# An fp32 attention and mixture-of-experts kernel: idle TensorE products in two waits, positions placed earlier, and another order of the end stage

### Which function is being tuned?

```python
# x: (2, 1024, 128); 16 heads of width 8; 32 experts, 4 chosen of each token; one shared expert
x = x + layernorm(attention(layernorm(x)))
def ffn(x):                                   # x here: layernorm of the sum above, xf: (2048, 128)
    shared = (silu(xf @ sg) * (xf @ su)) @ sd
    ...                                       # scores by group and expert, top_idx and gates of 4 experts
    pos = cumsum(onehot, axis=0)[arange(N * K), flat_e] - 1      # place of each choice in its expert
    keep = pos < capacity
    buf = zeros((E + 1, capacity, d)).at[e_s, p_s].set(xf[tok])[:E]
    h = silu(einsum('ecd,edh->ech', buf, wg)) * einsum('ecd,edh->ech', buf, wu)
    out_e = einsum('ech,ehd->ecd', h, wd)
    contrib = out_e[flat_e, minimum(pos, capacity - 1)] * (flat_g * keep)[:, None]
    return shared + zeros_like(xf).at[tok].add(contrib)
x = x + layernorm(ffn(layernorm(x)))
```

### What does the change do?

After the last part's score, TensorE runs eight idle products (identity by 512 columns of `xfT`, into a bank that nothing reads) and then the last part's positions, ahead of the second shared chunk; 22 idle products follow behind that chunk. VectorE places the last part before the first shared chunk's product, and ScalarE copies the last part's `xfT` and rows before the first chunk's silus. At the end TensorE runs 12 idle products before the sums; VectorE adds both pairs of rows of a chunk, TensorE adds two operands instead of three, the steps of the chunks are reordered on VectorE, `mv` and `std` become per-chunk, and one square root is taken ahead of the wait for the last shared products.

```diff
--- before.py
+++ after.py
@@ -294,6 +294,7 @@
         y_sent = [sem(f"y_sent{r}") for r in range(XR)]
         back_loaded = [sem(f"back_loaded{c}") for c in range(CHUNKS)]
         first_pair = sem("first_pair")
+        second_pair = sem("second_pair")
         sum_psum = sem("sum_psum")
         mv2_ready = sem("mv2_ready")
         std2_ready = sem("std2_ready")
@@ -601,7 +602,6 @@
 
             routing_root(0, PARTS[LAST][1])
             routing_root(1, 2 * PARTS[LAST][1])
-            shared_silus(0)
             act.wait_ge(xfT_psum, LAST + 1)
             sc.copy(xfT[:, PARTS[LAST][0] * P:], banks[:, bank_of(LAST), 0:PARTS[LAST][1] * P]).then_inc(xfT_ready, 1)
             act.wait_ge(xf_ready, LAST + 1)
@@ -609,6 +609,7 @@
             for t in range(PARTS[LAST][0], TILES):
                 last = sc.copy(rows[:, t % CT, :, 0:D], xf[:, t % CT:t % CT + 1, :].broadcast_to([P, TOPK, D]))
             last.then_inc(last_rows_built, 1)
+            shared_silus(0)
             gate(LAST)
             shared_silus(1)
             shared_out(0)
@@ -641,11 +642,12 @@
             pair(EPAIRS - 1, 1, more=False)
             shared_silus(2)
             shared_silus(3)
+            sc.activation(std[:, 0:CT], rstds[:, 0, :], ACT.Sqrt)
             act.wait_ge(late_psum, CHUNKS - EARLY)
 
             for c in range(CHUNKS):
                 act.wait_ge(mv2_ready, c + 1)
-                sc.activation(std[:, 0:CT], mv[:, :, 1], ACT.Sqrt, bias=eps_s[:, 0:1]).then_inc(std2_ready, 1)
+                sc.activation(stds[:, c, :], mvs[:, c, :, 1], ACT.Sqrt, bias=eps_s[:, 0:1]).then_inc(std2_ready, 1)
                 act.wait_ge(rstd2_ready, c + 1)
                 for t in range(CT):
                     last = sc.activation(fin[:, c, t, :], banks[:, SUM_BANKS[c], t * D:(t + 1) * D], ACT.Identity,
@@ -681,10 +683,10 @@
                                      wqkv[:, P + GROUPS * HD:], start=True, stop=True)
                 last.then_inc(qkv_psum, 1)
 
-            def idle_products(n, of, wide):
+            def idle_products(n, of, wide, bank=1):
 
                 for _ in range(n):
-                    te.matmul(banks[:, 1, 0:wide], ident[:], of, start=True, stop=True)
+                    te.matmul(banks[:, bank, 0:wide], ident[:], of, start=True, stop=True)
 
             idle_products(8, ident[:], P)
             turn_chunk(0)
@@ -897,10 +899,12 @@
             shared_up(0)
             turn_normed(LAST, (proj_taken, LAST + 1))()
             score(LAST)()
+            idle_products(8, xfT[:, 0:CH], CH, ROUTE_BANK)
+            positions(LAST, (scores_taken, LAST + 1))()
             shared_up(1)
             shared_down(0)
-            positions(LAST, (scores_taken, LAST + 1))()
             shared_down(1)
+            idle_products(22, xfT[:, 0:CH], CH, ROUTE_BANK)
 
 
             def turn_rows(k, r, first=False):
@@ -972,11 +976,12 @@
                         last = te.matmul(banks[:, SUM_BANKS[c], t * P:(t + 1) * P], shT[:, c % 2, h, t * P:(t + 1) * P], sd_s[:, h, :],
                                          start=(h == 0 and t == 0), stop=False)
                 last.then_inc(late_psum, 1)
+            idle_products(12, xfT[:, 0:CH], CH, 2)
             for c in range(CHUNKS):
                 pe.wait_ge(first_pair, c + 1)
                 te.matmul(banks[:, SUM_BANKS[c], :], ident[:], back[c][:, :, 0, :], start=False, stop=False)
-                te.matmul(banks[:, SUM_BANKS[c], :], ident[:], back[c][:, :, 2, :], start=False, stop=False)
-                te.matmul(banks[:, SUM_BANKS[c], :], ident[:], back[c][:, :, 3, :], start=False, stop=True).then_inc(sum_psum, 1)
+                pe.wait_ge(second_pair, c + 1)
+                te.matmul(banks[:, SUM_BANKS[c], :], ident[:], back[c][:, :, 2, :], start=False, stop=True).then_inc(sum_psum, 1)
 
 
         @block.vector
@@ -1355,11 +1360,11 @@
             norms(LAST)
             norms_again(LAST)
             inverse_norms(LAST)
-            shared_product(0)
             read_scores(LAST)
             choose(LAST)
             weigh_choices(LAST)
             place(LAST)
+            shared_product(0)
             shared_product(1)
 
 
@@ -1391,36 +1396,50 @@
             shared_product(3)
 
 
-            def add_first_pair(c):
+            def add_pairs(c):
                 dve.wait_ge(back_loaded[c], 16)
                 ve.tensor_tensor(back[c][:, :, 0, :], back[c][:, :, 0, :], back[c][:, :, 1, :], ALU.add).then_inc(first_pair, 1)
-
-            def add_input(c):
-
-                dve.wait_ge(normed2_ready, c + 1)
-                ve.tensor_tensor(fin[:, c], fin[:, c], xs[:, c * CT:(c + 1) * CT, :], ALU.add).then_inc(fin_ready, 1)
-
-            add_first_pair(0)
-            for c in range(CHUNKS):
-                if c + 1 < CHUNKS:
-                    add_first_pair(c + 1)
+                ve.tensor_tensor(back[c][:, :, 2, :], back[c][:, :, 2, :], back[c][:, :, 3, :], ALU.add).then_inc(second_pair, 1)
+
+            def moments_of_sum(c):
+
                 dve.wait_ge(sum_psum, c + 1)
                 total = banks[:, SUM_BANKS[c], :].rearrange("p (t d) -> p t d", d=D)
                 for t in range(CT):
                     last = ve.bn_stats(stats[:, t, :], total[:, t, :])
                 link(last)
-                if c:
-                    dve.wait_ge(rstd2_ready, c)
                 for t in range(CT):
-                    last = ve.bn_aggr(mv[:, t, :], stats[:, t, :])
+                    last = ve.bn_aggr(mvs[:, c, t, :], stats[:, t, :])
                 last.then_inc(mv2_ready, 1)
-                if c:
-                    add_input(c - 1)
+
+            def scale_of_sum(c):
+
                 dve.wait_ge(std2_ready, c + 1)
-                link(ve.reciprocal(rstd2[:, c, :], std[:, 0:CT]))
-                ve.scalar_tensor_tensor(out=minus2[:, c, :], in0=mv[:, :, 0], scalar=-1.0, in1=rstd2[:, c, :],
+                link(ve.reciprocal(rstd2[:, c, :], stds[:, c, :]))
+                ve.scalar_tensor_tensor(out=minus2[:, c, :], in0=mvs[:, c, :, 0], scalar=-1.0, in1=rstd2[:, c, :],
                                         op0=ALU.mult, op1=ALU.mult).then_inc(rstd2_ready, 1)
-            add_input(CHUNKS - 1)
+
+            def add_input(c):
+
+                dve.wait_ge(normed2_ready, c + 1)
+                ve.tensor_tensor(fin[:, c], fin[:, c], xs[:, c * CT:(c + 1) * CT, :], ALU.add).then_inc(fin_ready, 1)
+
+            add_pairs(0)
+            moments_of_sum(0)
+            add_pairs(1)
+            scale_of_sum(0)
+            add_pairs(2)
+            moments_of_sum(1)
+            scale_of_sum(1)
+            add_pairs(3)
+            moments_of_sum(2)
+            scale_of_sum(2)
+            add_input(0)
+            moments_of_sum(3)
+            add_input(1)
+            scale_of_sum(3)
+            add_input(2)
+            add_input(3)
 
 
 # ---- launch: one core; inputs and output as the reference has them ----
```

### What did one profiled run look like?

One profiled execution on the slowest core, in us unless ns is written; L12 is line 12 of the kernel. 1 busy time (PEld: TensorE's weight loads), 2 busy tenths in 40 slices (PEclk: granted clock), 3 DMA queues, 4 the chain that ended last, 5 costly groups with the idle time before them and its releaser, 6 DMA issues.

```text
span 499.8 us, 10497 instructions
## 1 busy us (share of the span) xinstructions
PE 451.9 (90%) x4227; PEld 228.7 (46%) x4227; DVE 198.2 (40%) x754; ACT 315.3 (63%) x412; POOL 155.0 (31%) x182
## 2 busy tenths in 40 slices
PE   6989999999999999999899887429999999999964
PEld 4432333343434434334344333417777777776521
DVE  5560210007362064624654558303333433433235
ACT  2639999989899898998789764203323323331114
POOL 4000000000105701057101746410656666667400
PEclk8799999999999999999899997759999999999978
DMA  4177869930001100011000126032755656610272
GB/s 110 41 160 161 180 146 317 373 131 2 1 3 34 55 2 3 1 33 48 6 3 5 40 81 198 7 94 71 197 146 146 179 171 191 177 35 23 59 289 85
DMA packets 51403, 50.01 MB, mean 100 GB/s; under 512 B 7415, under 2 KB 43519, under 8 KB 51354
## 3 DMA queue, kind: packets, MB, share of 16 engines
q1 hardware_dynamic: 46746, 43.22, 30.9%
q0 software_dynamic: 4608, 6.11, 3.9%
HBM read 29.64 MB, written 22.82 MB: 105 GB/s over the span
## 4 chain that ended last, share of the span: by engine, by line
PE 80%; DVE 6%; DMA 5%; issue 4%; ACT 3%; POOL 2%; POOLq 0%; SPq 0%; ACTq 0%; DVEq 0%
PE banks L738 22%; PE banks L748 22%; PE banks L924 15%; PE banks L943 8%; PE banks L911 2%; PE banks L761 2%; DMA slots_dram<-rows,slot_u 1%; ACT probs L579 1%; DMA probs<-routed_dram 1%; PE banks L879 1%; PE banks L673 1%; POOL routed_dram L492 1%; POOL slots_dram L483 1%; PE banks L805 1%; PE banks L977 1%
## 5 line engine op out<-in xcount | busy, mean ns | idle before, releaser
L579 ACT ACTIVATE probs<-banks 128x1024 f32<-128x1024 f32 x256 | 238.8, 1089 | 23.7 <-PE banks L738 23.3
L738 PE MATMUL banks<-region,kst 75*32 75x512 bf16 x2048 | 138.1, 382 | 0.6 <-ACT probs L579 0.6
L748 PE MATMUL banks<-probs,vals 128*32 128x512 f32 x1024 | 133.6, 597 | 0.7 <-ACT probs L579 0.6
L492 POOL DMA_INDIRECT routed_dram<-region x80 | 78.2, 977 | 64.1 <-DVE region L1382 44.3
L738 PEld LDWEIGHTS banks<-region,kst 75*32 75x32 bf16 x2048 | 49.2, 95 | 101.8 <-issue 52.2
L483 POOL DMA_INDIRECT slots_dram<-rows,slot_u x64 | 62.7, 980 | 103.3 <-DVE slot_u L1276 85.3
L628 ACT ACTIVATE xnT<-banks 128x320 f32<-128x320 f32 x64 | 28.0, 437 | 83.1 <-PE banks L924 83.1
L924 PE MATMUL banks<-region 128*128 128x320 f32 x256 | 77.4, 446 | 1.8 <-ACT region L620 0.9
L924 PEld LDWEIGHTS banks<-region 128*128 128x128 f32 x256 | 46.9, 194 | 25.6 <-issue 10.5
L1371 DVE TENSOR_TENSOR region<-xnT,banks 128x320 f32<-128x320 f32 x64 | 31.2, 488 | 62.3 <-ACT xnT L628 62.3
L475 POOL COPY rows<-xf 128x512 f32<-128x512 f32 x14 | 8.0, 612 | 140.0 <-DVE xf L1194 138.6
(11 more groups left out here) (185 smaller groups left out, 348.3 us busy)
## 6 DMA issues: line engine op xcount, KB each, us to landing
slots_dram<-blank SPq DMA_DIRECT2D x16, 325.0 KB, 9.7
region<-slots_dram SPq DMA_DIRECT2D x32, 130.0 KB
routed_dram<-zeros SPq DMA_DIRECT2D x16, 256.0 KB, 7.9
region<-L_ffn_wg_dram SPq DMA_DIRECT2D x16, 256.0 KB, 3.6
region<-L_ffn_wu_dram SPq DMA_DIRECT2D x16, 256.0 KB, 3.7
region<-L_ffn_wd_dram SPq DMA_DIRECT2D x16, 256.0 KB, 2.9
region<-qsplit SPq DMA_DIRECT2D x9, 384.0 KB
probs<-routed_dram SPq DMA_DIRECT2D x2, 1024.0 KB, 7.8
```

The lines of the kernel that those rows point to most:

```text
L492: gp.indirect_dma_start(out=routed_dram[:, :], out_offset=bass.IndirectOffsetOnAxis(ap=yrow[:, k % XR, c:c + 1].bitcast(U32), axis=0), in_ ...
L579: sc.activation(probs[:, p % PBUFS, :], banks[:, s:s + 2, :].rearrange("p a n -> p (a n)"), ACT.Exp, scale=SCALE).then_inc(exp_done, 1)
L738: last = te.matmul(banks[cg * VW:(cg + 1) * VW, 2 * (p % SBUFS) + j, :].rearrange("p (h n) -> p h n", h=REP), kst[:, keys + cg * VW:keys + ...
L748: mm = te.matmul(banks[32 * g:32 * g + VW, PV_BANK, :], vals[:, g, (t // KT) * KT + kt, :], probs[:, (p - 1 + g // 2) % PBUFS, g % 2 * CH: ...
```

### How fast was the old version?

| | us |
|---|---|
| median of three runs (lowest to highest) | 501.4 (500.8 to 503.23) |
| the profiled execution's own time | 501.56 |
| its span | 499.8 |
| TensorE (PE) busy in the span | 451.9 (90%) |
| VectorE busy | 198.2 (40%) |
| ScalarE busy | 315.3 (63%) |
| GpSimd (POOL) busy | 155.0 (31%) |

### What was expected?

The prediction took TensorE to bound the kernel both ahead of the experts and at the end. Its terms summed as 501.4 + 10 (ahead of the experts) + 3.8 (end) = 515 us, range 509 to 519 us.

### What happened to the run time?

Run time went up by 2.7%.

| | before | after |
|---|---|---|
| median, us (lowest to highest of 4 runs) | 501.1 (498.4 to 503.23) | 514.34 (512.0 to 516.4) |
| span of the profiled execution, us | 499.8 | 513.8 |
| TensorE busy, us | 451.9 (90%) | 478.8 (93%) |

The change makes the kernel slower: ratio 1.0266, 95% interval 1.0195 to 1.0337. TensorE's busy time rises by 26.9 us, and its share with it, while the time gets worse by 13.2 us. Ratios here come from undisturbed runs alone, while medians are taken over all runs, so a ratio can differ a little from the quotient of two medians.

The account below looks back on a forecast made before the run.

Parts of the forecast that it names:

- The price of a product: Idle products on TensorE: 0.86 us each at full clock, so 8, 22 and 12 need at least 6.9, 18.9 and 10.3 us.
- The prediction's way to a faster kernel: Ahead of the experts and at the end: an idle product costs one record, 0.43 us, giving 497 us; chance of faster 0.04.
- Positions: After the last part's score: the eight products end at 314 to 316 us, scattering moves by at most +1.3 us.
- The gap: Ahead of the experts: TensorE leaves the 22 13 us after 333.16 us, full clock returns about 3 us; net +10 us.
- the arrival of TensorE at the 22: Ahead of the experts: TensorE reaches the 22 idle products near 327 us and leaves them near 346 us.
- The end: Final sums: twelve products delay the first sum from 483.05 to 485.9 us, VectorE's last addition to near 501 us; +3.8 us.
- The sum: Whole kernel: 501.4 + 10 + 3.8 = 515 us, range 509 to 519 us; chance of slower 0.93.

### Why was the prediction right, and which of its terms were off?

It forecast 515 us (509 to 519) for a kernel of 501.4 us, as +10 us ahead of the experts and +3.8 us at the end. Measured: 514.34 us, +13.2 us. The main cause is the one it named: idle TensorE products that last longer than the waits they fill. With all of them taken out and the reordering kept, the kernel took 498.78 us, so they cost 15.6 us; with the 22 ahead of the experts alone taken out it took 505.41 us, with the 12 ahead of the end sums alone taken out 509.15 us. That is 8.9 and 5.2 us; if the three parts add up, 1.5 us are left for the eight ahead of the positions, which were not taken out alone.

- **The price of a product**: forecast 0.86 us at full clock, because a 512-column fp32 product is two records of 0.43 us. Right: 22 products took 18.89 us as 44 records, 12 took 10.3 us. The Trainium skill, FP8 and Floating Point Precision, TensorE Precision Notes, says that true fp32 takes four passes through the array; the trace agrees, as 0.859 us at 2.4 GHz is about 2060 cycles, four times 512 and a little. The prediction's way to a faster kernel, that a product costs one record of 0.43 us, fell with this.
- **Positions**: the prediction had the eight products end at 314 to 316 us and the scattering move by at most +1.3 us. In the profiled run of the change this held, but the bound was too tight. Counted from the last part's `xf`, the slots (the addresses that the scattering waits for) were ready after 11.64 us before and 10.69 us after the change (1.0 us earlier, the eight at full clock), but after 13.38 us in the run without the 12 (1.7 us later, the eight begun at half clock and ended 1 us past the forecast's 316). Both signs occur with the same instructions. Without any idle product it was 9.03 us: the eight cost 1.7 us at full clock and 4.4 us begun at half clock.
- **The gap**: forecast 13 us later for the first pair, less 3 us for a full clock. Measured in the two traces: 10.6 us later (345.40 us less 333.16 us, less the 1.6 us by which `xf` came later), less 2.8 us (from the turn to the first down products 9.52 us instead of 12.32 us). The step that was mis-sized is the arrival of TensorE at the 22, put at 327 us: on the time scale of before it was 324.9 us, since the eight had run at full clock throughout. Net +7.8 us instead of +10; in the run without the 12, with the eight begun at half clock, it was +10.5 us.
- **The end**: forecast +3.8 us, measured +4.5 us. The first sum was ready 12.0 us after the last shared product, as forecast. What the forecast did not have is a fall of the clock behind it: TensorE idled 1.97 us while VectorE added the second chunk's rows, the granted clock was 0.54 from 497.3 to 501 us, and that chunk's two products took 1.86 and 1.91 us. In the run without the 22, with the same twelve, the clock was 1.00 there, the two took 1.12 and 1.02 us, and the end was 25.47 us, 3 us longer than before. So the forecast 3.8 us lies between what two clock levels gave, which is partly luck.
- **The sum** comes out closer than its terms, by luck: against the profiled run the forecast was 2.2 us too long in the gap and 0.7 us too short at the end, and that run lost 1.6 us ahead of both, beside a lower granted clock late in the attention (0.77 against 0.96 from 280 to 300 us), which no term held.

That the reordering as a whole costs is refuted, not only argued: it alone gives 498.78 us against 501.21 us before. Part of that gain is in the end, 21.53 us instead of 22.52 us, the rest ahead of the experts, where the slots come 2.6 us earlier after `xf`. Which of its moves give the gain was not tried one by one.

### What carries over to other kernels?

Price a filler by the records of the same shape in the profile, not by the count of its products, and set it against the time at which the operand lands in the new order: a filler that runs past it is paid for nearly in full (the 22 and the 12 held TensorE about 11 and 6 us past their operands and cost 8.9 and 5.2 us). A warm clock gave back 2 to 3 us here for one dependent stage, and that is all the filler may cost. Work that stands behind a filler in an engine's program (here the positions on TensorE) is delayed by it, by an amount that depended here on the clock level at which the filler started (1.7 or 4.4 us).

### What did the runs show of the hardware that had not been expected?

Eight identical products behind the same instructions took 7.11 us in the profiled run of the change, at a granted clock of 1.00, and 9.15 to 9.17 us in the three other traces that have them; in the run without the 12 the clock began at 0.50 there. The Trainium skill, TensorE: Matmul & The Clock Gate, Part 1, names two levels, half and full clock, and the trace agrees: the stretch that holds 0.50 throughout is 309.66 to 312 us of the run without the 12. The instructions ahead of the eight were the same in all of these runs, and TensorE idled 2.83 to 2.85 us ahead of the last part's turn in each. In the three the granted clock had been 0.74 from 240 to 260 us and 1.00 from 260 to 300 us before it fell ahead of the eight; in the profiled run of the change it had been 0.77 from 280 to 300 us and did not fall there. What decides this is not shown, and with only the profiled executions traced, how often each case occurs isn't either. It moved the gap by 2.7 us (48.19 against 50.88 us).
